# Row-by-row reads for one gather in 112 of the edge sums, loops of 28 groups, and a last stage that opens with its router blocks side by side

## The edit

One of 112 gathers of an edge sum (the fourth of every 28th group) is no longer asked for by GpSimd: the sync engine reads its 128 node numbers from one partition, eight at a time, into registers, and asks for each row with a DMA of its own, into an area of its own. All loops of the edge sum now go over 28 groups instead of seven. In the last stage the first four blocks' logits are put beside each other in two banks, copied out by two instructions and added to the bias by one; additions of rows and the root for the second part move ahead of the first part's exponentials and gates.

```diff
 
 def segment_sum(nc, c, edges, take_from, add_to, ranges, next_slot, next_w):
 
+    SPAN = 4 * RING
+    READ = 8
+    NQ = NG // SPAN
+    OWN = (SPAN - 1, G - 1)
 
     def run(block, sb, sem):
         free = flat(c.A)
         msg = carve(free, 0, (RING * G, D))
         hot = carve(free, RING * G * D, (3, G, P))
+        own_rows = carve(free, RING * G * D + 3 * G * P, (D,))
+        own_list, own_turned = sb("own_list", [1, NQ * P], I32), sb("own_turned", [NQ, P], I32)
         idx, edge = sb("idx", [P, RING, G], I32), sb("edge", [P, RING, 3, G])
         acc = c.ps[0:3]
         rings = lambda name: [sem(f"{name}{h}") for h in range(RING)]
@@ -649,6 +649,13 @@
         landed, scaled, slots_free = rings("landed"), rings("scaled"), rings("slots_free")
         hot_ready, summed = [sem(f"hot_ready{s}") for s in range(3)], [sem(f"summed{s}") for s in range(3)]
         v, zero = sem("v"), sem("zero")
+        own_made, own_copied, own_in, own_landed, own_free = (sem(n) for n in ("own_made", "own_copied", "own_in", "own_landed", "own_free"))
+
+        def rows_of(u, j):
+            return own_rows if (u, j) == OWN else msg[:, u % RING * G + j, :]
+
+        def landings(u):
+            return 16 * sum((w, j) != OWN for w in range(u + 1) for j in range(G) if w % RING == u % RING)
 
         def node_tiles(eng, g):
 
@@ -659,13 +666,25 @@
         @block.sync
         def _(sp):
             load_w(sp, c, next_slot, next_w)
+            sp.wait_ge(own_copied, 1)
+            sp.dma_start(own_list[:].rearrange("o (q p) -> o q p", p=P), own_turned[:]).then_inc(own_in, 16)
+            sp.wait_ge(own_in, 16)
+            with sp.Fori(0, NQ) as q:
+                take(sp, own_free)
+                for p in range(0, P, READ):
+                    _, at = nc.values_load_multi_w_load_instructions(
+                        own_list[0:1, bass.ds(q * P + p, READ)], engines=[mybir.EngineType.SP], min_val=0, max_val=N - 1,
+                        skip_runtime_bounds_check_because=GATHERED)
+                    for u in range(READ):
+                        sp.dma_start(own_rows[p + u:p + u + 1, :], c.h_dram[bass.ds(at[u], 1), :]).then_inc(own_landed, 16)
 
         @block.gpsimd
         def _(pool):
-            with pool.Fori(0, NG // RING):
-                for h in range(RING):
+            with pool.Fori(0, NQ):
+                for u in range(SPAN):
+                    h = u % RING
                     take(pool, idx_ready[h])
-                    for j in range(G):
+                    for j in range(G - (u == OWN[0])):
                         pool.indirect_dma_start(msg[:, h * G + j, :], None, c.h_dram,
                                                 bass.IndirectOffsetOnAxis(ap=idx[:, h, j:j + 1], axis=0)
                                                 ).then_inc(landed[h], 16)
@@ -678,43 +697,51 @@
                 act.sem_inc(keys_ready[h], 1)
                 act.copy(idx[:, h, :], edge[:, h, take_from, :]).then_inc(idx_ready[h], 1)
 
-            def scale(q, h):
-                act.wait_ge(landed[h], q * (16 * G) + 16 * G)
+            def scale(q, u):
+                h = u % RING
+                act.wait_ge(landed[h], q * landings(SPAN - RING + h) + landings(u))
+                if u == OWN[0]:
+                    take(act, own_landed, 16 * P)
                 for j in range(G):
-                    m = msg[:, h * G + j, :]
+                    m = rows_of(u, j)
                     ins = act.activation(m, m, ACT.Identity, scale=edge[:, h, WEIGHT, j:j + 1])
                 ins.then_inc(scaled[h], 1)
 
             for h in range(RING):
                 fetch(h, h)
-            for h in range(LEAD):
-                scale(0, h)
-            with act.Fori(0, NG // RING - 1) as q:
-                for h in range(RING):
-                    scale(q + (h + LEAD) // RING, (h + LEAD) % RING)
-                    take(act, slots_free[h])
-                    fetch((q + 1) * RING + h, h)
-            for h in range(LEAD, RING):
-                scale(NG // RING - 1, h)
+            for u in range(LEAD):
+                scale(0, u)
+            with act.Fori(0, NQ - 1) as q:
+                for u in range(SPAN):
+                    scale(q + (u + LEAD) // SPAN, (u + LEAD) % SPAN)
+                    take(act, slots_free[u % RING])
+                    fetch(q * SPAN + u + RING, u % RING)
+            for u in range(SPAN):
+                if u + LEAD < SPAN:
+                    scale(NQ - 1, u + LEAD)
+                if u + RING < SPAN:
+                    take(act, slots_free[u % RING])
+                    fetch((NQ - 1) * SPAN + u + RING, u % RING)
 
         @block.tensor
         def _(pe):
-            def products(h, s):
+            def products(u, s):
                 take(pe, hot_ready[s])
                 for k in range(KD):
                     for j in range(G):
-                        mm = pe.matmul(acc[s][:, k * P:(k + 1) * P], msg[:, h * G + j, k * P:(k + 1) * P], hot[:, s, j, :],
+                        mm = pe.matmul(acc[s][:, k * P:(k + 1) * P], rows_of(u, j)[:, k * P:(k + 1) * P], hot[:, s, j, :],
                                        start=(j == 0), stop=(j == G - 1))
                 mm.then_inc(summed[s], 1)
 
-            with pe.Fori(0, NG // RING) as q:
-                for h in range(RING):
-                    take(pe, scaled[h])
-                    products(h, h % 2)
-                    lo, hi = node_tiles(mybir.EngineType.PE, q * RING + h)
+            pe.transpose(c.ps[4][0:NQ, 0:P], edges[:, take_from, OWN[0] * G + OWN[1]::SPAN * G], c.ident[:]).then_inc(own_made, 1)
+            with pe.Fori(0, NQ) as q:
+                for u in range(SPAN):
+                    take(pe, scaled[u % RING])
+                    products(u, u % 2)
+                    lo, hi = node_tiles(mybir.EngineType.PE, q * SPAN + u)
                     with pe.If(lo + 1 < hi):
                         with pe.Fori(lo + 1, hi):
-                            products(h, 2)
+                            products(u, 2)
 
         @block.vector
         def _(dve):
@@ -733,24 +760,30 @@
                 cols = c.T[:, :, bass.ds(b * P, P)]
                 chain(dve, dve.tensor_tensor(cols, cols, acc[s][:, 0:D].rearrange("p (k n) -> p k n", k=KD), ALU.add), v)
 
-            def finish(h, lo, hi):
+            def finish(u, lo, hi):
+                h = u % RING
                 with dve.If(lo + 1 < hi):
                     with dve.Fori(lo + 1, hi) as b:
                         skip = nc.s_assert_within(b - lo, 1, FULL, skip_runtime_bounds_check_because=CLAMPED)
                         matrices(h, skip, 2)
                         add(b, 2)
-                add(lo, h % 2)
+                add(lo, u % 2)
                 dve.sem_inc(slots_free[h], 1)
+                if u == OWN[0]:
+                    dve.sem_inc(own_free, 1)
+
+            dve.wait_ge(own_made, 1)
+            dve.tensor_copy(own_turned[:], c.ps[4][0:NQ, 0:P]).then_inc(own_copied, 1)
+            dve.sem_inc(own_free, 1)
             chain(dve, dve.memset(c.T[:], 0.0), zero)
-            with dve.Fori(0, NG // RING) as q:
+            with dve.Fori(0, NQ) as q:
                 last = None
-                for h in range(RING):
-                    take(dve, keys_ready[h])
-                    matrices(h, None, h % 2)
+                for u in range(SPAN):
+                    take(dve, keys_ready[u % RING])
+                    matrices(u % RING, None, u % 2)
                     if last:
                         finish(*last)
-                    last = (h, *node_tiles(mybir.EngineType.DVE, q * RING + h))
+                    last = (u, *node_tiles(mybir.EngineType.DVE, q * SPAN + u))
                 finish(*last)
     stage(nc, run, "segment_sum")
...
-        turn_at = lambda b: up[2] if b < head and b % 2 else seven
-        lg_at = lambda b: (up[0] if b < head else seven)[0:ne, 0:BLK]
-        list_at = lambda b: (up[1] if b < head else seven)[:, BLK:BLK + 2 * ne]
+        turn_at = lambda b: (seven, up[2], low[0], low[1])[b] if b < head else seven
+        lg_at = lambda b: (up[0], wide)[b // 2][0:ne, b % 2 * BLK:(b % 2 + 1) * BLK] if b < head else seven[0:ne, 0:BLK]
+        list_at = lambda b: up[1][:, b * 2 * ne:(b + 1) * 2 * ne] if b < head else seven[:, BLK:BLK + 2 * ne]
+        head_lists = carve(af, 10800, (head // 2, 2 * BLK))[0:ne]
         w_in, mlp_in, v, v_dve, made = (sem(n) for n in ("w_in", "mlp_in", "v", "v_dve", "made"))
         residual_ready, sum_free, cols_ready, cols_free = (pair(sem, n) for n in ("residual_ready", "sum_free", "cols_ready", "cols_free"))
@@ -2029,6 +2063,8 @@
                     take(act, cols_free[s])
                 apply_affine(act, c, col[s], cols_block(c, b), ACT.Identity).then_inc(cols_ready[s], 1)
+            assert TAIL_PARTS[0] == (0, 4) and TAIL_PARTS[1] == (4, 9)
+
             def step(kind, b):
                 if kind == "turn":
```

(65 more changed lines are left out.)

## What the kernel has to compute

```python
def _hconv(x, src, dst, ew, w1, b1, w2, b2, g, b):
    h = jax.nn.relu(x @ w1 + b1)
    msg = ew[:, None] * h[src]
    agg = jax.ops.segment_sum(msg, dst, num_segments=x.shape[0])
    h = agg @ w2 + b2
    return jax.nn.relu(_bn(h, g, b))
...
# the last block: 4 experts, the best 2 of each node
all_out = _experts_mlp(x, eW1, eb1, eW2, eb2, eW3, eb3)
shared = _shared_mlp(x, sW1, sb1, sW2, sb2, sW3, sb3)
gates = jax.nn.softmax(x @ gW + gb, axis=-1)
topv, topi = jax.lax.top_k(gates, TOPK)
topw = jax.nn.softmax(topv, axis=-1)
sel = jnp.take_along_axis(all_out, topi[:, :, None, :], axis=-1)
return shared + jnp.sum(sel * topw[:, :, None, :], axis=-1)
```

## The kernel as it stood

| | |
|---|---|
| median of three runs | 6044.69 us (6039.37 to 6047.9) |
| the profiled execution | 6029.98 us, span 6028.2 us |
| busy: TensorE, VectorE, ScalarE, GpSimd | 3826.9, 2038.9, 1931.2, 3003.0 us |
| gathers of both edge sums | 2836.6 to 5501.6 us, 1568 of them, 1522.8 us busy |
| last gather of the first sum, first of the second | 4084.91 and 4246.58 us |
| the last stage | from about 5,600 us to the end |

### Profiler output for the unedited kernel

The page is one execution under the profiler, slowest core; times in us unless marked ns, Lnnn a source line. Parts: engine busy times, 40 slices in busy tenths (PEclk is TensorE's granted clock), DMA queues, the critical chain, the costliest instruction groups (busy, mean ns, idle before and its releaser), DMA issues. The chain is left out here.

```text
span 6028.2 us, 83007 instructions
## 1 busy us (share of the span) xinstructions
PE 3826.9 (63%) x19451; PEld 3286.6 (55%) x19452; DVE 2038.9 (34%) x5455; ACT 1931.2 (32%) x4745; POOL 3003.0 (50%) x2662
## 2 busy tenths in 40 slices
PE   3666666666675999995454455556444555556589
PEld 3555555555654888884444454555444444456367
DVE  6444444555365111115121222224211222223554
ACT  2222222222242222224233332335333233233543
POOL 4888888888200222222666565560565665563010
PEclk9777788888866999997677777778677777778699
DMA  8666666666503555544222222221322222221000
GB/s 235 89 88 88 88 88 87 88 88 85 151 0 116 187 184 188 185 141 153 84 84 81 82 82 78 80 82 33 96 84 79 83 82 79 79 83 43 20 17 22
DMA packets 351436, 569.77 MB, mean 95 GB/s; under 512 B 61633, under 2 KB 270937, under 8 KB 348526
## 3 DMA queue, kind: packets, MB, share of 16 engines
q0 software_dynamic: 199952, 342.11, 28.3%
q1 hardware_dynamic: 150190, 206.52, 10.6%
q10 hardware_dynamic: 1200, 20.05, 0.8%
HBM read 405.42 MB, written 163.06 MB: 94 GB/s over the span
## 5 line engine op out<-in xcount | busy, mean ns | idle before, releaser
L669 POOL DMA_INDIRECT A<-h_rows,segment_sum_idx x1568 | 1522.8, 971 | 1235.4 <-POOLq L69 723.0
L706 PE MATMUL bank<-A 128*128 128x128 f32 x7808 | 1285.7, 337 | 1273.0 <-PEq L69 975.3
L706 PEld LDWEIGHTS bank<-A 128*128 128x128 f32 x7808 | 1226.3, 250 | 1332.9 <-issue 1332.5
L408 POOL DMA_INDIRECT node_sums<-T,scattered_sum_idx x784 | 1218.3, 1554 | 313.3 <-issue 226.4
L734 DVE TENSOR_TENSOR T<-T,bank 128x256 f32 x488 | 204.8, 420 | 1624.3 <-DVEq L69 1426.7
L479 PE MATMUL bank<-X,T 128*128 x1952 | 628.8, 480 | 90.7 <-PEq L69 70.2
L685 ACT ACTIVATE A<-A,segment_sum_edge 128x256 f32<-128x256 f32 x1568 | 666.9, 496 | 49.5 <-DMA A<-h_rows,segment_sum_idx 42.6
L473 PE MATMUL bank<-T 128*128 128x128 f32 x1952 | 350.2, 336 | 434.0 <-PEq L69 431.3
L677 ACT COPY segment_sum_edge<-edges 128x12 f32 (+1 forms) x392 | 77.2, 197 | 1624.5 <-ACTq L69 1076.9
L479 PEld LDWEIGHTS bank<-X,T 128*128 128x128 f32 x1952 | 461.3, 248 | 187.4 <-issue 111.4
L473 PEld LDWEIGHTS bank<-T 128*128 128x128 f32 x1952 | 309.2, 238 | 447.9 <-issue 442.7
(11 more groups left out here) (305 smaller groups left out, 4522.1 us busy)
## 6 DMA issues: line engine op xcount, KB each, us to landing
T<-in_L_ffn_W SPq DMA_DIRECT2D x52, 1024.0 KB
A<-in_L_ffn_W SPq DMA_DIRECT2D x52, 1024.0 KB
T<-src_lanes SPq DMA_DIRECT2D x196, 128.0 KB
A<-h_rows,segment_sum_idx POOLq DMA_INDIRECT x1568
node_sums<-A ACTq DMA_DIRECT2D x3, 6528.0 KB, 38.9
A<-node_sums SPq DMA_DIRECT2D x36, 512.0 KB, 5.3
h_rows<-A SPq DMA_DIRECT2D x50, 256.0 KB, 2.1
node_sums<-T,scattered_sum_idx POOLq DMA_INDIRECT x784, 3.8
```

What stands on the lines that cost most here:

```text
L408: pool.indirect_dma_start(c.sum_dram[at % COPIES], bass.IndirectOffsetOnAxis(ap=idx[:, h % LR, j:j + 1], axis=0), msg[:, h % LR * G + j, : ...
L669: pool.indirect_dma_start(msg[:, h * G + j, :], None, c.h_dram, bass.IndirectOffsetOnAxis(ap=idx[:, h, j:j + 1], axis=0)).then_inc(landed[ ...
L706: mm = pe.matmul(acc[s][:, k * P:(k + 1) * P], msg[:, h * G + j, k * P:(k + 1) * P], hot[:, s, j, :], start=(j == 0), stop=(j == G - 1))
```

## A guess before measuring

The prediction took GpSimd and the ring behind it to pace both edge sums. Gains of 17.5 us (gathers), 25 us (loop ends) and 7 us (last stage) made 6044.7 less 49.5, 5995 us, range 5880 to 6090.

## Measured

The edit cost 1.4% of the run time.

The changed kernel takes 6128.86 us (median of six, 6117.12 to 6134.49) where the kernel before takes 6045.36 us beside it: a ratio of 1.0136 with a 95% interval of 1.0122 to 1.0149, about 82 us slower. A faster kernel, 5995 us, had been forecast. The profiled execution took 6127.02 us, span 6125.3 us.

What follows compares the result with a forecast made beforehand.

Steps and rivals of the forecast that it cites:

- The step that failed first: Row reads in both edge sums: the sync engine does nothing else and is expected to keep up, at no added time.
- the 150 us that the prediction allowed: Edge sums: a round's 128 rows must all land within about 24 groups, 150 us, or 1.2 us each.
- The rival with the sync engine: Edge sums: row DMAs cost about 2.1 us each, 1,880 us a sum, kernel some 7,300 us; slower overall 0.24.
- The second step that failed: Loop ends of the edge sums: 14 where there were 56, 0.6 us gained for each of 42, 25 us.
- the stop from one loop end: Edge sum loop end: VectorE's last addition came after 8.80 us idle, no next product prepared; GpSimd stood for 4.54 us.
- The milder rival of the prediction: Fourfold loop bodies leave the instruction store; some 5 us per group boundary missed, ending near 6,090 us; slower overall 0.24.
- The 14 gathers: Edge sums: seven gathers fewer on GpSimd in each, 14 times 1.25 us, 17.5 us gained if the product chain allows.
- The last stage's opening: Start of the last stage: waits between four short copies, turns and additions become two and one, an estimated 7 us gained.

## Review

### Why the prediction was wrong

The measured time is 6129 us, outside 5880 to 6090 us, and slower by 1.4% where 0.8% faster was forecast. The main cause is the reading row by row, as three kernels on one chip show: with one DMA a round in place of the 128 single reads the kernel took 6038.4 us, with them 6128.2 us, and the kernel before 6044.9 us. The reads cost about 90 us (94 us by the ratios, 1.0138 and 0.9983); everything else in the change together gains about 7. A read here is the whole way of doing it: the single DMAs, the reading of the node numbers into registers, and the sync engine's code for both.

The step that failed first was the sync engine's: the prediction said that it does nothing else, asked only whether its rows land in time, and put the cost at zero when they do. They do land in time, at about 1.1 us a row, and ScalarE never waits for them. Even the 150 us that the prediction allowed was narrow: the longest round of reads took 166 us and was still early. But while they run, the chain between TensorE and VectorE is slower. In a round of 28 groups, cut into quarters of seven, the second quarter took 47.3 us and the third 47.3 us with the reads, and 43.3 and 45.4 us with one DMA; in the first quarter, at whose end the reads begin, and in the last, for about half of which they still run, the difference is turned round or smaller (48.6 against 49.6, and 45.6 against 44.2). The rival with the sync engine had the right actor and the wrong way: it supposed that a row costs 2.1 us and that the sum lasts as long as its reads, at 7,300 us.

How the chain gets slower is only partly known. It is hardly the gathers' data: from the last gather of a group to its last landing 2.61 us pass while the reads run and 2.67 us otherwise, and a packet of the gathers takes 151 ns in both. It is hardly GpSimd's issue, 0.97 us a gather in both kernels. One rival is TensorE's clock, and it was not tried. With the reads the granted clock was 0.71 in both sums and one matmul took 348 ns on average, 1,354 us busy in all; with one DMA it was 0.72, 338 ns and 1,293 us. At 2.4 GHz a matmul took 278 ns and at 1.2 GHz 429 ns in both kernels, so the 61 us come from the share of them at each level. But with TensorE's loop alone over 28 groups the clock was as low, 0.71 and 0.72, with 342 ns and 1,314 us, and that kernel lost nothing (ratio 1.0004). Whether the lower clock with the reads makes the loss or follows from the longer stops is not shown. The stops themselves are seen in VectorE's waits for TensorE's products. With the reads, VectorE's timeline in the second round shows this (start, us, idle before and what ended it):

```profile
3096.27 0.42 DVE L761 TENSOR_TENSOR T<-T,bank 128x256 f32 x1 [9.29 <-DVEq L70]
3097.72 0.69 DVE L753 TENSOR_TENSOR A<-iota,segment_sum_edge 128x512 f32<-128x512 f32 x1 [1.02 <-DVEq L70]
3098.32 0.41 DVE L761 TENSOR_TENSOR T<-T,bank 128x256 f32 x1
...
3104.38 0.42 DVE L761 TENSOR_TENSOR T<-T,bank 128x256 f32 x1 [3.55 <-DVEq L70]
...
3115.82 0.42 DVE L761 TENSOR_TENSOR T<-T,bank 128x256 f32 x1 [9.30 <-DVEq L70]
```

Three additions in 19.55 us (3096.27 to 3115.82) are 6.5 us for a group, against 5.0 us that GpSimd needs for four gathers. With every gather on GpSimd and the same loops, a stretch of the second round:

```profile
3090.00 0.42 DVE L743 TENSOR_TENSOR T<-T,bank 128x256 f32 x1 [2.07 <-issue]
...
3100.33 0.42 DVE L743 TENSOR_TENSOR T<-T,bank 128x256 f32 x1 [8.19 <-DVEq L69]
...
3107.51 0.42 DVE L743 TENSOR_TENSOR T<-T,bank 128x256 f32 x1 [4.67 <-DVEq L69]
...
3109.57 0.41 DVE L743 TENSOR_TENSOR T<-T,bank 128x256 f32 x1
...
3113.54 0.42 DVE L743 TENSOR_TENSOR T<-T,bank 128x256 f32 x1 [1.84 <-DVEq L69]
```

Four additions in 23.54 us are 5.9 us for a group. Both are single stretches, and long and short waits alternate in either; the difference rests on the quarters above. Fixed addresses, so no reads into registers, kept part of the loss on another chip (36 us); whether the rest is due to the reads of the node numbers, to the sync engine's own code, or only to the longer time for which the DMAs run, stays open. So does what holds TensorE's products back.

The second step that failed was the loop ends. The prediction counted 0.6 us of gain for each of 42 loop ends that go, 25 us, and put the longer code at nothing in its sum. The loops over 28 groups alone took 6085.5 us against 6051.2 us, a loss of some 37 us by the ratio of 1.0061, with nothing else changed but the order of banks and additions that goes with them. With the code written out four times and the work left in its old order, every seventh group's stop included, the loss was some 58 us (ratio 1.0096, 1.0066 to 1.0125). So the stops that go may give back some 20 us, near the 25 us that were counted, though the intervals overlap; what was missing is the price of the code. The prediction read the stop from one loop end, with 8.80 us of idle time ahead of the last addition. Over all 56 loop ends of the kernel before that idle time is about 2.5 us, less than the 3.4 us ahead of the other additions. The milder rival of the prediction, code that is loaded again in each round, was real: 300 instruction loads in the two sums instead of 10. But it does not end at 6090 us by itself: 37 us lost in place of 25 gained takes the forecast from 5995 to 6057 us, and its own 5 us at each of 14 rounds would have given 6065. Nor does it bite where the engine stands longest. TensorE's branch took 3.7 us instead of 0.2 and, with its loop alone made longer, the time stayed (ratio 1.0004, 0.9992 to 1.0017). VectorE's idle time at its loop end, where nothing is prepared ahead, went from 0.8 to 4.7 us on average with the loops alone, 46 us over 12 loop-backs, and is the likeliest place of the loss; VectorE's loop was not made longer alone. The Trainium skill, in "Runtime: NRT & Kernel Launch", section "Instruction fetch mechanics", says that a taken branch whose target is not in the stretch of code held must first fetch it. By that rule a body longer than what is held makes each jump back a stall; the trace agrees, with 3.7 us at TensorE's branch.

Two terms were on the right side, and one was too small. The 14 gathers were counted as 17.5 us, 1.25 us each. From the kernel with all gathers on GpSimd to the one that leaves 14 out and fills their rows with one DMA a round, about 30 us went (ratios 1.0032 and 0.9983, whose intervals, 1.0019 to 1.0046 and 0.997 to 0.9996, do not meet). Some 12 us of them are seen in the traces as shorter idle time at VectorE's loop ends, so the gathers may be worth the 18 us that are left, as counted. The last stage's opening was counted as 7 us and gave about 19 us (ratio 0.9969, 0.9955 to 0.9984), of which the trace shows 14 us behind the last gather.

The sum by what was measured: 37 us for the loops, 94 us for the reads, less 30 us for the gathers and 19 us for the last stage, is 82 us, and 82 us is what the change costs. What this checks is the loops and the last stage: 37 less 19 us, measured on one chip, against 19 us for both together on another (1.0032). The other two terms are differences of runs on that second chip and close the sum by themselves.

### What to carry to other kernels

An idle engine is not a free one: reading many rows one by one can slow a chain of waits that never waits for them, so price it by a run that puts one DMA in their place, and look at the stretches in which they run and those in which they don't. Before a loop body is written out longer, compare the page's instruction queues: loads that appear inside a loop can cost at a loop end, here 3 to 4 us of VectorE's time, and cost nothing at TensorE's. Read a stop from all its occurrences, not from one. The issuer that is saved must be worth more than its replacement costs others: here 14 gathers were worth 18 to 30 us and 1792 row reads cost 94.

### What the runs showed of the hardware

Row reads of 1 KB at addresses from registers were issued 0.8 to 1.3 us apart over a round, though the median issue itself is 237 ns; at fixed addresses they were 0.33 to 0.48 us apart in all rounds but the first of each sum. Over 14 rounds the reads ran for about 1,880 us and cost 94 us; those at fixed addresses ran for about 52 us a round, 778 us in 14 with the slower first rounds, and cost 36 us. That is near 5% of the time for which they run in both cases, though no gather became clearly slower. TensorE's records end a product well before it is reported done: in the kernel before, the semaphore that releases VectorE's addition rose 4.3 us (median of 488 products), and for a tenth of them over 14 us, after the modelled end of the last matmul.
